# A mixture-of-experts loop in 39 tiles of 256 rows, two groups of units per PSUM bank, weights split in pieces of 1024, the down projection adding into one accumulator

## The chip, the cores and the metric

The kernel runs on one core of a Trainium2 chip. The metric is the device time of one execution in microseconds (us), lower is better. TensorE does the matmuls, ScalarE and VectorE the elementwise work, GpSimd (POOL) the gate arithmetic and the indirect DMAs, SyncE (SP) issues the other DMAs.

## The reference

One transformer layer on x of 16 x 256 x 256 (batch, token, channel) in float32: banded self attention, cross attention with 77 more keys, each with a residual and a layer norm, then a feed-forward part with 8 experts. Only the last is touched. Each token goes to its two best experts:

```
logits = einsum('bth,eh->bte', x, router_w) + router_b
topv, topi = top_k(logits, 2)
gates = softmax(topv, axis=-1)
for e in range(8):                       # gate_w, up_w, down_w: one of each per expert
    w = sum(gates * (topi == e), axis=-1)
    h = silu(einsum('bth,fh->btf', x, gw)) * einsum('bth,fh->btf', x, uw)     # f: 1024 units
    acc = acc + einsum('btf,hf->bth', h, dw) * w[..., None]
x = layernorm(x + acc)
```

## The kernel before

Four stages stand one behind another: `project_first`, `attention` twice, `experts`, `finish`. The cross attention scatters each token's normalised row, with its token number, expert and gates, into a buffer `xs` in memory, sorted by expert, and writes the residual to `sum`. `experts` then works through `xs` in tiles of `TM` = 384 rows, `NTILE` = 29 of them. That number is fixed: it is the most that 8192 routed rows can need when each of the 8 experts pads its own to full tiles. A table computed at the start gives each tile its expert and its first row; tiles past the last full one work on spare rows. Each tile does all of the work, whatever it holds:

- SP (`load`) loads the expert's gate and up weights (`gu_raw`, 1 MB each, two sets), the tile's rows (`xs`), and the down weights (`wd_raw`, 1 MB, one set).
- float32 numbers are multiplied as a high and a low part: hi x hi, hi x lo and lo x hi. ScalarE casts the high part (`gu_hi`, `x_hi`, `h_hi`, `wd[..., 0]`), VectorE subtracts it to get the low part (`gu_lo`, `x_lo`, `h_lo`, `wd[..., 1]`).
- TensorE (`tile`) goes over the 8 groups `m` of 128 units: 12 matmuls each, six into a gate bank and six into an up bank, 384 columns wide, the two pairs of banks in turn. Then `turn` transposes the next tile's rows, and the down projection follows, one block `t` of 128 rows after another: for each `m` a matmul of 512 columns (h_hi against both parts of the weights, into the two halves of a bank) and one of 256 (h_lo).
- ScalarE makes silu of the gate bank, VectorE multiplies it with the up bank to `h`, both split `h`, and in between both split the next tile's gate and up weights piece by piece (`gu_part`), then its rows (`x_part`) and down weights (`wd_part`, `WDQ` = 4 pieces).
- The two halves of a down bank are joined and scaled by the gate: ScalarE makes `cross` from the second half, VectorE adds the first (`y`).
- POOL (`gates`, `add`) computes the gates of the next tile and adds `y` to `sum` by an indirect DMA per block of 128 rows. The adds of a tile start only when those of the tile before have landed.

All engines run their own instruction streams in the order of the code and wait on semaphores. `steps` runs the body twice written out, then as a loop over pairs of tiles, then once more. TensorE's order in a tile is fixed by its `tile`, and that of ScalarE and VectorE by theirs.

Of the kernel before, what the change touches and what calls it, by code (L numbers as in the profile page):

```python
# [7 lines left out]
B, N, C, H, D = 16, 256, 256, 16, 16  # L8
# [12 lines left out]
TM = 384  # L21
TMT = TM // P
WDQ = 4
# [1147 lines left out]
def experts(nc, hbm, kept):  # L1171
# [8 lines left out]
    with ctx:  # L1180
# [20 lines left out]
        silu = sb("silu", [P, 2, TM])  # L1201
        h = sb("h", [P, 2, TM])
        h_hi, h_lo = sb("h_hi", [P, FM, TM], fp32r), sb("h_lo", [P, FM, TM], fp32r)
        cross = sb("cross", [P, 2, C])
# [16 lines left out]
        y_bank = [bank(f"y{i}") for i in range(2)]  # L1221
        t_bank = [bank(f"t{i}") for i in range(2)]
# [9 lines left out]
        y_filled, cross_ready, y_ready = sem("y_filled"), sem("cross_ready"), sem("y_ready")  # L1232
# [10 lines left out]

        def y_place(st, t):

            return (t + st.par * TMT) % 2

        @block.sync
        def _(sp):
# [17 lines left out]
            def load(st):  # L1267
# [3 lines left out]
                if st.since(2):  # L1271
                    sp.wait_ge(gu_split, st.s * FM - FM)
# [21 lines left out]
        def _(pe):  # L1294
            def turn(st):
                pe.wait_ge(xs_loaded[st.par], st.half * 16 + 16)
                for k in range(KT):
                    for t in range(TMT):
                        last = nc.tensor.transpose(t_bank[k][:, t * P:(t + 1) * P],
# [5 lines left out]
            def tile(st):  # L1305
                pe.wait_ge(x_split, st.s + 1)
                for m in range(FM):
                    if st.since(1) or m >= 2:
                        pe.wait_ge(h_ready, st.s * FM + (m - 1))
                    pe.wait_ge(gu_split, st.s * FM + (m + 1))  # L1310
                    for i, out in enumerate((g_bank, u_bank)):
                        for k in range(KT):
                            hi, lo = (a[:, i, k, m * P:(m + 1) * P] for a in (gu_hi, gu_lo))
                            nc.tensor.matmul(out[m % 2][:, 0:TM], hi, x_hi[:, k], start=(k == 0), stop=False)  # L1314
                            nc.tensor.matmul(out[m % 2][:, 0:TM], hi, x_lo[:, k], start=False, stop=False)  # L1315
                            last = nc.tensor.matmul(out[m % 2][:, 0:TM], lo, x_hi[:, k], start=False,  # L1316
                                                    stop=(k == KT - 1))
                    last.then_inc(gu_filled, 1)
# [3 lines left out]
                for t in range(TMT):  # L1322
                    if st.since(1) or t >= 2:
                        pe.wait_ge(y_ready, st.s * TMT + (t - 1))
                    out = y_bank[y_place(st, t)]
                    for m in range(FM):
                        if t == 0:
                            pe.wait_ge(h_split, st.s * FM + (m + 1))
# [429 lines left out]
```

## Time and profile before

| | |
|---|---|
| runs | 1799.72, 1802.8 and 1808.16 us, median 1802.8 |
| the profiled execution | 1801.36 us, its span from first to last instruction 1799.5 us |
| TensorE matmul / weight load busy | 1606.7 us (89%) / 1251.8 us (70%) |
| VectorE busy | 1189.2 us (66%) |
| ScalarE busy | 951.5 us (53%) |
| POOL busy | 412.3 us (23%) |
| mean granted TensorE clock | 0.950 |
| DMA | 278.12 MB, 155 GB/s on the mean |

The profile is one execution. PE is TensorE's matmuls, PEld its weight loads, DVE VectorE, ACT ScalarE. A granted clock of 1.00 is 2.4 GHz and 0.50 is 1.2 GHz. A matmul's start is recorded and its end modelled, so that busy times of matmuls overlap; what one costs in a stream is read from start to start. A busy share over the whole span mixes the attention stages, which the change leaves alone, with the expert stage.

### The profile page before, as it was taken

Reading aid. Unit: us, or ns where it says so; the run is one execution under the profiler, and the core shown is the slowest. Engines: PE = TensorE matmul, PEld = TensorE weight load, DVE = VectorE, ACT = ScalarE, POOL = GpSimd, SP = SyncE. Lnnn points to the kernel's source line nnn. Section 1 sums busy time; section 2 is a strip of 40 time slices with the busy share of each in tenths; the row PEclk is TensorE's granted clock in tenths of the full one; section 3 lists DMA queues with packets and bytes.
Section 4 is the critical chain, followed back from the end, with each engine's and each line's share of the span. In section 5 each row is a group of like instructions: output and inputs, shape, how many; then the busy total and the mean of one; then the engine's idle time right before and its main releaser. Section 6 shows DMA issues by size and latency. Waiting matters only on the chain. (4 is left out here: it accounts for less than half of the span.)

```text
span 1799.5 us, 37137 instructions
## 1 busy us (share of the span) xinstructions
PE 1606.7 (89%) x11278; PEld 1251.8 (70%) x11278; DVE 1189.2 (66%) x3321; ACT 951.5 (53%) x2250; POOL 412.3 (23%) x574
## 2 busy tenths in 40 slices
PE   6867999999779899999993899999999999999990
PEld 5745777777524444444442899999999999999990
DVE  2435666666367687787773777677777777777764
ACT  3432444444324445555553567666666766666654
POOL 2000232222201121221221222322322232222310
PEclk9987999999959899999996899999999999999995
DMA  8997889999715554545621834543554454455416
GB/s 220 266 249 140 186 179 191 197 200 197 190 38 150 144 130 119 141 120 122 144 74 52 298 122 149 175 149 117 172 168 124 145 175 154 120 164 175 117 12 195
DMA packets 223489, 278.12 MB, mean 155 GB/s; under 512 B 53184, under 2 KB 183744, under 8 KB 212288
## 3 DMA queue, kind: packets, MB, share of 16 engines
q1 hardware_dynamic: 205984, 255.04, 52.2%
q0 software_dynamic: 15600, 19.93, 5.5%
q10 hardware_dynamic: 1840, 2.35, 0.4%
q8 instruction: 34, 0.56, 0.1%
q14 instruction: 31, 0.25, 0.0%
HBM read 196.13 MB, written 80.33 MB: 154 GB/s over the span
## 5 line engine op out<-in xcount | busy, mean ns | idle before, releaser
L888 DVE TENSOR_REDUCE c_nm<-c_sm 128x1 f32<-128x333 f32 x512 | 245.5, 490 | 98.7 <-PE c_sm L539 93.8
L1333 PE MATMUL e_y<-e_wd,e_h_hi 128*128 128x512 f32 x696 | 252.5, 402 | 1.7
L784 ACT ACTIVATE c_pm<-c_st 128x512 f32<-128x512 f32 x256 | 139.4, 598 | 207.2 <-PE c_st L561 206.9
L1517 POOL DMA_INDIRECT scratch_sum<-e_y,e_home x87 | 137.7, 1582 | 347.3 <-DVE e_y L1479 320.8
L1465 DVE TENSOR_TENSOR e_h<-e_u,e_silu 128x384 f32<-128x384 f32 x232 | 129.4, 558 | 103.4 <-ACT e_silu L1375 103.4
L539 PE MATMUL c_sm<-ks,qs 96*128 96x333 bf16 x512 | 165.3, 331 | 24.9 <-DVE c_nm L888 11.9
L1375 ACT ACTIVATE e_silu<-e_g 128x384 f32<-128x384 f32 x232 | 113.9, 491 | 138.7 <-PE e_u L1316 138.7
L1437 DVE TENSOR_TENSOR e_gu_lo<-gu_raw,e_gu_hi 128x256 fp32r<-128x256 f32 x464 | 176.8, 423 | 8.3
L1336 PE MATMUL e_y<-e_wd,e_h_lo 128*128 128x256 f32 x696 | 181.6, 281 | 0.0
L1348 ACT CAST e_gu_hi<-gu_raw 128x256 fp32r<-128x256 f32 x464 | 162.6, 403 | 15.0 <-PEq L345 15.0
L1314 PE MATMUL e_g<-e_x_hi,e_gu_hi 128*128 128x384 f32 x464 | 156.5, 337 | 2.0 <-DVE e_x_lo L1450 2.0
L1315 PE MATMUL e_g<-e_x_lo,e_gu_hi 128*128 128x384 f32 x464 | 156.2, 337 | 0.0
L1316 PE MATMUL e_u<-e_x_hi,e_gu_lo 128*128 128x384 f32 x464 | 156.2, 337 | 0.0
L1314 PE MATMUL e_u<-e_x_hi,e_gu_hi 128*128 128x384 f32 x464 | 156.2, 337 | 0.0
L1316 PE MATMUL e_g<-e_x_hi,e_gu_lo 128*128 128x384 f32 x464 | 156.2, 337 | 0.0
L1315 PE MATMUL e_u<-e_x_lo,e_gu_hi 128*128 128x384 f32 x464 | 156.2, 337 | 0.0
L1333 PEld LDWEIGHTS e_y<-e_wd,e_h_hi 128*128 128x128 f32 x696 | 128.8, 188 | 33.8 <-DVE e_y L1479 10.6
L539 PEld LDWEIGHTS c_sm<-ks,qs 96*128 96x128 bf16 x512 | 51.4, 101 | 132.4 <-DVE c_nm L888 73.1
L891 DVE TENSOR_REDUCE b_nm<-b_sm 128x2 f32<-128x272 f32 x256 | 107.7, 430 | 52.0 <-PE b_sm L545 48.5
L784 ACT ACTIVATE b_pm<-b_st 128x272 f32<-128x272 f32 x256 | 92.5, 396 | 86.6 <-PE b_st L567 83.1
L1336 PEld LDWEIGHTS e_y<-e_wd,e_h_lo 128*128 128x128 f32 x696 | 130.8, 188 | 5.3 <-DVE e_h_lo L1470 0.2
L1470 DVE TENSOR_TENSOR e_h_lo<-e_h,e_h_hi 128x384 fp32r<-128x384 f32 x232 | 127.8, 551 | 4.6 <-ACT e_h_hi L1379 4.6
(200 smaller groups left out, 3390.8 us busy)
## 6 DMA issues: line engine op xcount, KB each, us to landing
gu_raw<-in_wg SPq DMA_DIRECT2D x29, 1024.0 KB, 7.3
gu_raw<-in_wu SPq DMA_DIRECT2D x29, 1024.0 KB, 10.1
wd_raw<-in_wd SPq DMA_DIRECT2D x29, 1024.0 KB, 4.8
va<-scratch_v SPq DMA_DIRECT2D x32, 512.0 KB, 6.8
qs<-scratch_q SPq DMA_DIRECT2D x64, 192.0 KB, 3.1
e_xs<-scratch_xs SPq DMA_DIRECT2D x29, 390.0 KB, 11.0
scratch_v<-a_vo SPq DMA_DIRECT2D x16, 512.0 KB, 5.8
qs<-scratch_q SPq DMA_DIRECT2D x64, 128.0 KB, 3.0
```

Of the source, the lines that this page charges most:

```text
L539: last = nc.tensor.matmul(out[:, 0:NK], qs[0:ROWS, st.par, h, t * P:(t + 1) * P], ks[0:ROWS, st.par, h, 0:NK], start=True, stop=True)
L784: nc.scalar.activation(pm[:, g % 2, h % HU], st_bank[e][:, 0:wide], ACT.Exp, scale=SCALE).then_inc(st_drained, 1)
L888: nc.vector.reduce_max(nm[:, st.par, n // TT, n % TT:n % TT + 1], sm_bank[n % 2][:, 0:NK], AX.X, negate=True).then_inc(sm_drained, 1)
L1314: nc.tensor.matmul(out[m % 2][:, 0:TM], hi, x_hi[:, k], start=(k == 0), stop=False)
L1315: nc.tensor.matmul(out[m % 2][:, 0:TM], hi, x_lo[:, k], start=False, stop=False)
L1316: last = nc.tensor.matmul(out[m % 2][:, 0:TM], lo, x_hi[:, k], start=False, stop=(k == KT - 1))
L1333: last = nc.tensor.matmul(out[:], hi, wd[:, st.par, m].rearrange("p a n -> p (a n)"), start=(m == 0), stop=(m == FM - 1))
L1336: nc.tensor.matmul(out[:, 0:C], lo, wd[:, st.par, m, 0], start=False, stop=False)
L1348: last = nc.scalar.copy(gu_hi[:, i, :, m * P:(m + 1) * P], gu_raw[:, st.par, i, :, m * P:(m + 1) * P])
L1437: last = nc.vector.tensor_tensor(gu_lo[:, i, :, cut], gu_raw[:, st.par, i, :, cut], gu_hi[:, i, :, cut], ALU.subtract)
L1465: nc.vector.tensor_tensor(h[:, m % 2], u_bank[m % 2][:, 0:TM], silu[:, m % 2], ALU.mult).then_inc(h_ready, 1)
L1517: pool.indirect_dma_start(out=hbm["sum"], out_offset=bass.IndirectOffsetOnAxis(ap=home[:, st.par, t:t + 1], axis=0), in_=y[:, st.par, t], ...
```

## The change

A tile has 256 rows, two blocks of 128, so `NTILE` becomes 39. A bank of 512 float32 now holds the results of two groups of 128 units side by side (`MM` = 2): TensorE, ScalarE and VectorE go over 4 double groups `g` (`MP` = 4) in place of 8 groups. Silu, the product and the split of `h` are over 512 elements; a piece of gate and up weights is 2 x 2 x 256 = 1024 elements in one instruction, where it was two of 256; a piece of down weights is 1024 where it was 512. `gu_filled` is now counted once when the gate bank is full and once when the up bank is. The rows turned fit in one bank, `t_bank`. In the down projection the two blocks alternate within each `m`, each with its own bank, and all three products add into the same 256 columns; `cross` and VectorE's part in `y` are gone, and ScalarE writes `y`, for which it now waits for `added`.

```diff
-TM = 384
+TM = 256
-WDQ = 4
+WDQ = 2
+MM = 2
+MP = FM // MM
...
-                for m in range(FM):
-                    if st.since(1) or m >= 2:
-                        pe.wait_ge(h_ready, st.s * FM + (m - 1))
-                    pe.wait_ge(gu_split, st.s * FM + (m + 1))
-                    for i, out in enumerate((g_bank, u_bank)):
-                        for k in range(KT):
-                            hi, lo = (a[:, i, k, m * P:(m + 1) * P] for a in (gu_hi, gu_lo))
-                            nc.tensor.matmul(out[m % 2][:, 0:TM], hi, x_hi[:, k], start=(k == 0), stop=False)
...
+                for g in range(MP):
+                    if st.since(1) or g >= 2:
+                        pe.wait_ge(h_ready, st.s * MP + (g - 1))
+                    pe.wait_ge(gu_split, st.s * MP + (g + 1))
+                    for i, bank in enumerate((g_bank, u_bank)):
+                        for j in range(MM):
+                            out, m = bank[g % 2][:, j * TM:(j + 1) * TM], g * MM + j
+                            for k in range(KT):
+                                hi, lo = (a[:, i, k, m * P:(m + 1) * P] for a in (gu_hi, gu_lo))
+                                nc.tensor.matmul(out, hi, x_hi[:, k], start=(k == 0), stop=False)
+                                nc.tensor.matmul(out, hi, x_lo[:, k], start=False, stop=False)
+                                last = nc.tensor.matmul(out, lo, x_hi[:, k], start=False, stop=(k == KT - 1))
+                        last.then_inc(gu_filled, 1)
...
+                if st.since(1):
+                    pe.wait_ge(y_ready, st.s * TMT)
+                for g in range(MP):
+                    pe.wait_ge(h_split, st.s * MP + (g + 1))
+                    for m in range(g * MM, (g + 1) * MM):
+                        for t in range(TMT):
+                            hi, lo = (a[:, m, t * P:(t + 1) * P] for a in (h_hi, h_lo))
+                            out = y_bank[t][:, 0:C]
+                            nc.tensor.matmul(out, hi, wd[:, st.par, m, 0], start=(m == 0), stop=False)
+                            nc.tensor.matmul(out, hi, wd[:, st.par, m, 1], start=False, stop=False)
+                            last = nc.tensor.matmul(out, lo, wd[:, st.par, m, 0], start=False, stop=(m == FM - 1))
...
             first = Step(0, 0, 0, 0, 0)
-            for m in range(FM):
-                gu_part(first, m)
-            x_part(first)
+            for g in range(MP):
+                gu_part(first, g)
+                if g == 0:
+                    x_part(first)
...
+                for g in range(MP):
+                    act.wait_ge(gu_filled, st.s * (2 * MP) + (2 * g + 1))
+                    if st.since(1) or g >= 2:
+                        act.wait_ge(h_ready, st.s * MP + (g - 1))
+                    nc.scalar.activation(silu[:, g % 2].rearrange("p m t -> p (m t)"), g_bank[g % 2][:], ACT.Silu
+                                         ).then_inc(silu_ready, 1)
                     if st.before(NTILE - 1):
-                        gu_part(following(st), m)
-                    act.wait_ge(h_ready, st.s * FM + (m + 1))
-                    nc.scalar.copy(h_hi[:, m], h[:, m % 2]).then_inc(h_high, 1)
+                        act.wait_ge(gu_filled, st.s * (2 * MP) + (2 * g + 2))
+                        gu_part(following(st), g)
+                    act.wait_ge(h_ready, st.s * MP + (g + 1))
+                    nc.scalar.copy(h_hi[:, g * MM:(g + 1) * MM], h[:, g % 2]).then_inc(h_high, 1)
...
+                if st.since(2):
+                    act.wait_ge(added, st.s * (TMT * 16) - TMT * 16)
                 for t in range(TMT):
                     act.wait_ge(y_filled, st.s * TMT + (t + 1))
-                    nc.scalar.activation(cross[:, y_place(st, t)], y_bank[y_place(st, t)][:, C:], ACT.Identity,
-                                         scale=gate[:, st.par, t:t + 1]).then_inc(cross_ready, 1)
+                    nc.scalar.activation(y[:, st.par, t], y_bank[t][:, 0:C], ACT.Identity,
+                                         scale=gate[:, st.par, t:t + 1]).then_inc(y_ready, 1)
```

On TensorE, at the end of a turn and the start of the down projection, the kernel before has these rows (an instruction's line, what it writes and reads, its shape, its waits):

```order
L1299 MATMUL e_t<-consts,e_xs 128x128 x5
L1333 MATMUL e_y<-e_wd,e_h_hi 128x512 [waits e_h_split,e_wd_split]
L1336 MATMUL e_y<-e_wd,e_h_lo 128x256
L1333 MATMUL e_y<-e_wd,e_h_hi 128x512 [waits e_h_split]
L1336 MATMUL e_y<-e_wd,e_h_lo 128x256
```

And the changed kernel in the same place:

```order
L1296 MATMUL e_t<-consts,e_xs 128x128 x3
L1328 MATMUL e_y<-e_wd,e_h_hi 128x256 [waits e_h_split,e_wd_split]
L1329 MATMUL e_y<-e_wd,e_h_hi 128x256
L1330 MATMUL e_y<-e_wd,e_h_lo 128x256
L1328 MATMUL e_y<-e_wd,e_h_hi 128x256
```

The matmul of 512 columns has become two of 256 with the same weights, each with a weight load of its own, and the wait for `h_split` stands before every twelfth matmul.

On ScalarE, within a tile, a group of the kernel before reads:

```order
L1375 ACTIVATE e_silu<-e_g 128x384 [waits e_h_ready,e_gu_filled]
L1348 CAST e_gu_hi<-gu_raw 128x2x128 x2
L1379 CAST e_h_hi<-e_h 128x384 [waits e_h_ready]
```

And a double group of the changed kernel:

```order
L1368 ACTIVATE e_silu<-e_g 128x512 [waits e_h_ready,e_gu_filled]
L1343 CAST e_gu_hi<-gu_raw 128x4x256 [waits e_gu_filled]
L1374 CAST e_h_hi<-e_h 128x512 [waits e_h_ready]
```

The cast of the next tile's weights has got a wait for the group's up bank, and the cast of `h` stands behind it.

## Rows read from the trace of the kernel before

**Rows 1.** Windows, the middle of the expert stage: busy time of each engine.

```profile
core 0: us, PE busy (x) PEld busy (x) DVE busy (x) ACT busy (x) POOL busy (x), PEclk, DMA share, GB/s
1016.43:1722.16 705.73, 704.12 (x4052) 666.90 (x4050) 514.85 (x1109) 458.90 (x1107) 195.78 (x245) 1.00 0.48 151
```

**Rows 2.** Timeline, start and end of the stage: start us, us, instruction, count.

```profile
994.03 1.54 PE L1299 MATMUL e_t<-consts,e_xs 128*128 128x128 f32 x6 [23.48 <-DMA e_xs<-scratch_xs]
995.61 0.86 ACT L1360 CAST e_x_hi<-e_t 128x384 fp32r<-128x384 f32 x2 [5.68 <-PE e_t L1299]
996.51 1.02 DVE L1450 TENSOR_TENSOR e_x_lo<-e_t,e_x_hi 128x384 fp32r<-128x384 f32 x2 [0.93 <-ACT e_x_hi L1360]
997.58 0.69 PE L1314 MATMUL e_g<-e_x_hi,e_gu_hi 128*128 128x384 f32 x1 [2.01 <-DVE e_x_lo L1450]
...
1016.43 0.82 PE L1299 MATMUL e_t<-consts,e_xs 128*128 128x128 f32 x6
...
1722.16 0.82 PE L1299 MATMUL e_t<-consts,e_xs 128*128 128x128 f32 x6
...
1756.53 0.40 PE L1333 MATMUL e_y<-e_wd,e_h_hi 128*128 128x512 f32 x1
1758.71 1.57 POOL L1517 DMA_INDIRECT scratch_sum<-e_y,e_home  x1 [1.25 <-DVE e_y L1479]
```

**Rows 3.** Timeline of TensorE's matmuls, a turn and the down projection behind it.

```profile
1304.55 0.82 PE L1299 MATMUL e_t<-consts,e_xs 128*128 128x128 f32 x6
1305.12 0.48 PE L1333 MATMUL e_y<-e_wd,e_h_hi 128*128 128x512 f32 x1
1305.44 0.28 PE L1336 MATMUL e_y<-e_wd,e_h_lo 128*128 128x256 f32 x1
1305.56 0.40 PE L1333 MATMUL e_y<-e_wd,e_h_hi 128*128 128x512 f32 x1
1305.79 0.28 PE L1336 MATMUL e_y<-e_wd,e_h_lo 128*128 128x256 f32 x1
...
1307.56 0.40 PE L1336 MATMUL e_y<-e_wd,e_h_lo 128*128 128x256 f32 x2
1307.80 0.63 PE L1333 MATMUL e_y<-e_wd,e_h_hi 128*128 128x512 f32 x2
```

**Rows 4.** Timeline of TensorE's weight loads, in the same down projection.

```profile
1305.44 0.19 PEld L1333 LDWEIGHTS e_y<-e_wd,e_h_hi 128*128 128x128 f32 x1
```

**Rows 5.** Groups, 1016.43 to 1722.16: count, busy us, mean ns, idle before, releaser.

```profile
L1437 DVE TENSOR_TENSOR e_gu_lo<-gu_raw,e_gu_hi 128x256 fp32r<-128x256 f32 x433 | 165.6, 424 | 8.0
L1348 ACT CAST e_gu_hi<-gu_raw 128x256 fp32r<-128x256 f32 x432 | 152.0, 403 | 0.0
L1465 DVE TENSOR_TENSOR e_h<-e_u,e_silu 128x384 f32<-128x384 f32 x216 | 120.4, 558 | 94.7 <-ACT e_silu L1375 94.7
L1333 PEld LDWEIGHTS e_y<-e_wd,e_h_hi 128*128 128x128 f32 x648 | 119.9, 188 | 31.8 <-DVE e_y L1479 10.2
L1379 ACT CAST e_h_hi<-e_h 128x384 fp32r<-128x384 f32 x216 | 111.1, 514 | 7.6
L1375 ACT ACTIVATE e_silu<-e_g 128x384 f32<-128x384 f32 x216 | 106.1, 491 | 128.5 <-PE e_u L1316 128.5
L1444 DVE TENSOR_TENSOR e_wd<-wd_raw,e_wd 128x512 fp32r<-128x512 f32 x108 | 67.1, 683 | 0.0
L1354 ACT CAST e_wd<-wd_raw 128x512 fp32r<-128x512 f32 x108 | 59.2, 629 | 0.0
L1387 ACT ACTIVATE e_cross<-e_y,e_gate 128x256 f32<-128x256 f32 x81 | 38.7, 477 | 110.7 <-PE e_y L1333 110.7
```

**Rows 6.** Windows, one tile's burst of loads (columns as in rows 1).

```profile
1310.60:1321.00 10.40, 10.35 (x59) 9.68 (x58) 4.89 (x11) 4.66 (x12) 4.75 (x3) 1.00 0.93 312
```

**Rows 7.** The page's DMA issues: KB each, us to landing.

```profile
gu_raw<-in_wu SPq DMA_DIRECT2D x29, 1024.0 KB, 10.1
```

**Rows 8.** Timeline of POOL, last add of a tile and the gates.

```profile
1315.89 1.56 POOL L1517 DMA_INDIRECT scratch_sum<-e_y,e_home  x1 [0.65 <-issue]
1323.89 0.32 POOL L1497 COPY e_home<-e_xs 128x3 uint32<-128x3 uint32 x1 [6.44 <-DMA scratch_sum<-e_y,e_home]
...
1326.05 0.29 POOL L1504 TENSOR_TENSOR e_gate<-e_gate,e_xs 128x3 f32<-128x3 f32 x1
```

More of the change, by code:

```diff
@@ L1220, in experts @@
         u_bank = [bank(f"u{i}") for i in range(2)]
-        y_bank = [bank(f"y{i}") for i in range(2)]
-        t_bank = [bank(f"t{i}") for i in range(2)]
+        y_bank = [bank(f"y{i}") for i in range(TMT)]
+        t_bank = bank("t")
         map_ready, first_padded, padded = sem("map_ready"), sem("first_padded"), sem("padded")
@@ L1298, in turn @@
                     for t in range(TMT):
[L1299 removed]
+                        last = nc.tensor.transpose(t_bank[:, k * TM + t * P:k * TM + (t + 1) * P],
                                                    xs[:, st.par, t, k * P:(k + 1) * P], const[:, IDENT:IDENT + P])
@@ L1321, in tile @@
                 pe.wait_ge(wd_split, st.s * WDQ + WDQ)
[L1322 to L1325, printed above, removed]
-                    for m in range(FM):
-                        if t == 0:
-                            pe.wait_ge(h_split, st.s * FM + (m + 1))
-                        hi, lo = (a[:, m, t * P:(t + 1) * P] for a in (h_hi, h_lo))
-                        for high in (True, False) if m < FM - 1 else (False, True):
-                            if high:
-                                last = nc.tensor.matmul(out[:], hi, wd[:, st.par, m].rearrange("p a n -> p (a n)"),
-                                                        start=(m == 0), stop=(m == FM - 1))
-                            else:
-                                nc.tensor.matmul(out[:, 0:C], lo, wd[:, st.par, m, 0], start=False, stop=False)
-                    last.then_inc(y_filled, 1)
+                if st.since(1):
[9 more added lines that the diff above has]
+                            last = nc.tensor.matmul(out, lo, wd[:, st.par, m, 0], start=False, stop=(m == FM - 1))
+                            if m == FM - 1:
+                                last.then_inc(y_filled, 1)
             steps(pe, tile, total=NTILE, front=2, back=1)
@@ L1448, in x_part @@
                 dve.wait_ge(x_high, st.s + 1)
-                for k in range(KT):
-                    last = nc.vector.tensor_tensor(x_lo[:, k], t_bank[k][:, 0:TM], x_hi[:, k], ALU.subtract)
-                last.then_inc(x_split, 1)
+                nc.vector.tensor_tensor(x_lo[:].rearrange("p k t -> p (k t)"), t_bank[:],
+                                        x_hi[:].rearrange("p k t -> p (k t)"), ALU.subtract).then_inc(x_split, 1)
             first = Step(0, 0, 0, 0, 0)
-            for m in range(FM):
-                gu_part(first, m)
-            x_part(first)
+            for g in range(MP):
+                gu_part(first, g)
+                if g == 0:
+                    x_part(first)
             for q in range(WDQ):
```

73 lines of the change are left out of this document (25 added, 48 removed).

## The prediction

> **What bounds the kernel now.** I read the windows first: in the long middle of the expert stage TensorE is at full granted clock and busy 704 of 706 us, while VectorE has 514.85 us, ScalarE 458.90 us and the DMA engines a share of 0.48 [rows 1]. So this stage is paced by TensorE. A matmul's end is modelled, so from here on I use start times. The turns (the transposes that open the second half of each tile) stand once per tile: 27 periods between 1016.43 and 1722.16, 26.14 us each [rows 2]. The whole matmul stretch runs from 997.58 to 1756.93, 759.35 us. 29 tiles of 26.14 are 758.0; the last has no turn (-0.57); so the first tile costs some 1.9 us more than a later one, which I keep as it is. TensorE idles before almost nothing: of the waits only the third accumulator's (VectorE's y, 10.2 us over 27 tiles, 0.38 per tile) shows [rows 5]. Nothing outside this stage is touched, so the forecast is a new period times a new count.
>
> **The tile count.** (8192 + 8 x 383) // 384 = 29 tiles, or 11,136 padded rows; (8192 + 8 x 255) // 256 = 39 tiles, or 9,984. The loop does the same work in each tile whatever it holds: 10.3% fewer rows pass the matmuls, and 34% more often all of one expert's weights are loaded and split.
>
> **TensorE's new period.** Before, a tile has 96 matmuls of 384 columns, 24 of 512 and 24 of 256, and six turns: 55,296 columns. After, it has 144 matmuls of 256 columns and four turns: 36,864. What must be found is the start-to-start time of a 256-column matmul that carries its own weight load. The kernel has them: one starts at 1305.44 and its successor at 1305.56; where two stand together, three starts span 0.24 us, from 1307.56 to 1307.80 [rows 3]. So 0.12 by the direct reading. The other bound is the share by columns: 26.14 less turn (0.57), stall (0.38) and late first matmul (0.09) is 25.10 us, 0.454 ns per column, 0.116 for 256. I take 0.119, near the direct reading. The period is then 144 x 0.119 = 17.14, four turns at 0.095 (six take 0.57) = 0.38, and the late first matmul behind them (0.32 in place of 0.23, so 0.09) [rows 3]: 17.61 us. The stall of 0.38 goes, since both accumulators are now filled side by side and drained within 1 us, 12 us before they are wanted.
>
> The Trainium skill, in "TensorE: Matmul & The Clock Gate", section Back-to-back issue gap, gives N / 2.4 + 2.5 ns, which is 109 ns for 256 columns; by it 5,616 matmuls would take 55 us less than my sum and the kernel would come to 1676. The trace does not bear it out: the same formula gives 216 ns for 512 columns, and rows 3 have 230 to 240.
>
> **Weight splits on ScalarE and VectorE.** These grow in number of tiles, not per tile, and are merged: 16 casts and 16 subtractions of 256 elements become four each of 1024, and the four of 512 on the down weights become two of 1024. No row shows 1024 elements. ScalarE takes 403, 514 and 629 ns for 256, 384 and 512 [rows 5]: 0.883 ns an element and 177 fixed, so 1.08 us. VectorE takes 424 and 683 for 256 and 512: 1.20 us. Upper bound: four times the short ones, 1.61 and 1.70. The 384-wide work of the hidden layer becomes 512-wide: product 0.69 (from 558), h_lo 0.68, silu 0.60 (from 491), h_hi 0.63. VectorE per tile: 4 x 1.20 + 2 x 1.20 + 4 x 0.69 + 4 x 0.68 + 0.69 for x = 13.4 us, where it has 19.1 now (514.85 / 27), and y is no longer its work. ScalarE: 6 x 1.08 + 4 x 0.60 + 4 x 0.63 + 0.6 + 2 x 0.48 = 13.0, from 17.0. Both are under 17.6, so both stay hidden.
>
> **The new waits within a tile.** A group of TensorE is 24 matmuls, 2.86 us. VectorE has 0.69 + 1.20 + 0.68 = 2.57 us in it, ScalarE 2.31. ScalarE now waits for both halves of the group before it casts the next weights, and behind that cast stands h_hi, and behind VectorE's subtraction h_lo. After the last group's end this is 1.08 + 1.20 + 0.68 and about 0.1 of handoffs, 3.1 us. TensorE wants the last h_lo after the turn and three of four groups of the down projection: 0.38 + 0.09 + 36 x 0.119 = 4.75. Slack 1.7 us. x_lo follows 0.7 later, 3.8 of the 6.1 us. The down weights' split ends at about 6.2, just as the next tile starts, and VectorE's next product is due 2.9 after that. So I charge nothing; with that cover gone each excess us costs 39.
>
> **Loads and adds.** SP's queue still issues a burst of 3 MB of weights and the rows per tile once the split of the down weights is over. In the burst the DMA engines are busy 0.93 of 10.4 us [rows 6], and the last weight load lands 10.1 us after issue [rows 7]: it fits 17.6. Per tile the share is 0.48 x 26.14 = 12.5 us, so at most 0.71 of the new period. On POOL, the serial part of a tile is handoff 0.8, first add 1.9, from the second add's issue to its landing 8.0, gates 2.45 [rows 8]: 13.2 of 17.6, slack 4.4. ScalarE's new wait for the adds of two tiles earlier is for something landed 6 us before.
>
> **Start and end.** The first turn to the first matmul is 3.55 us; four transposes for six (1.54 us, 0.2 each, so -0.4), one cast for two (0.86 to 0.6) and one subtraction for two (1.02 to 0.7) save 1.0 [rows 2]. The weights' further splits now stand behind x there, but a group of matmuls lasts at least 2.86 us, and one cast and subtraction 2.3. At the end, before: two operations of 0.48, a handoff of 0.8, one add of 1.6 behind the last matmul. After: y of the first half starts 0.36 earlier, but two adds are then issued in a row: 0.9 + 1.9 + 1.6 = 4.4, where it was 3.35 [rows 2]: +1.0.
>
> **Sum.** 39 x 17.61 = 686.8, less the missing last turn 0.5, plus the first tile's 1.9: 688.2, which is 71.1 under 759.35; start -1.0, end +1.0. From the profiled execution's 1801.4 that is 1730; the median of the runs is 1.4 above that execution, so 1731.
>
> **Rivals.**
> - *Weight loads bind (slower).* There are 148 x 39 = 5,772 of them, for 4,350, each recorded with 188 ns [rows 5]. They already overlap: two loads in 0.35 us, 0.176 each. If the narrow matmul is quick only because a wide one stands next to it, a pure stream runs between 0.12 and 0.176; half-way, 0.148, the tile takes 21.8 us and the kernel 1893. It decides from 0.1317 on: (26.14 x 29 / 39 - 0.47) / 144. Against it: the load stamped 1305.44 [rows 4] starts with the narrow matmul of the same stamp and its own matmul starts at 1305.56, so a load needs no more than 0.12; and the pair at 1307.56 keeps that pace. Chance 0.06.
>  The Trainium skill speaks for this rival: "Perfetto Trace Analysis", section Identifying the Most-Contended Engine, takes the busy share of the weight loads as the measure of how near TensorE is to its limit. Here that is 666.90 of 705.73 us, 94%; taken literally, 1.33 times the loads at 0.94 would make the stretch 953 us and the kernel 1995.
> - *Adds or loads land late.* If landing goes from 8.0 to 13.5 in denser traffic, POOL's loop takes 18.7, and the kernel 1773; in proportion to the DMA share (0.71 / 0.48) it would be 11.9 and still hidden. Chance 0.08.
> - *ScalarE and VectorE pace the tile.* With the upper bounds a group needs 0.69 + 1.70 + 0.68 = 3.07 on VectorE against 2.86, 0.6 late by the last group, the chain behind it 4.1 of 4.75: just uncovered, 0.2 a tile, 1738. Chance 0.04.
> - *Matmuls run at the pace by columns or below* (0.116 and less): 1714 or less. Inside my own case.
>
> **How the numbers follow.** My case, TensorE paced at 0.116 to 0.122, has 0.80: 0.116 gives 1714, 0.122 gives 1748. Late landings and the side engines 0.12, all faster than before; loads binding 0.06; the rest 0.02 no change. Late landings can reach past the break-even of 19.4 us a tile (landing over 14), for which I put 0.01 more on slower. The range reaches from 1712 to 1760. About 0.5% (9 us) is what can be told from no change: faster 0.91, same 0.02, slower 0.07.
>
> **What would show it.** Turns 17.6 us apart, 37 times; narrow matmuls 0.119 apart in all of the stretch; granted clock 1.00; no wait of TensorE on h_lo, x_lo or y; a cast of 1024 in 1.1 us, a subtraction in 1.2; POOL still waiting for a landing and then for y. I am wrong if the pitch of the pure 256 stream is above 0.13, or if TensorE shows a wait of over 1 us in each tile.

## The result, and the profile after

The changed kernel takes 1730.0 us, the median of 4 runs (1724.1 to 1732.6), where the kernel before has 1801.8 (1799.7 to 1808.2): a ratio of 0.959, 95% interval 0.956 to 0.963. Predicted were 1731, between 1712 and 1760. Five later runs of the same kernel gave 1723.1 (1719.3 to 1726.3), ratio 0.954 (0.952 to 0.957). Part of that spread is in stages that the change does not touch: in the profiles of before, of after and of the experiments, VectorE's first instruction of the expert stage stands anywhere between 984.6 and 995.5 us. So below I compare the period of a tile as well as the total.

The windows of 36 tiles in the middle of the stage, from one turn to another (to compare with [rows 1]):

```profile
core 0: us, PE busy (x) PEld busy (x) DVE busy (x) ACT busy (x) POOL busy (x), PEclk, DMA share, GB/s
1031.78:1660.34 628.56, 628.56 (x5330) 628.56 (x5329) 460.74 (x541) 416.97 (x612) 257.38 (x257) 1.00 0.64 207
```

TensorE has no idle time, at full granted clock (the level of 2.4 GHz). Per tile VectorE has 12.8 us, ScalarE 11.6 and POOL 7.1. POOL is the surprise: with two adds per tile it is as busy as with three in [rows 1] (195.78 / 27 = 7.25).

The timeline of the start, of two later turns and of the end (as in [rows 2]):

```profile
996.72 1.11 PE L1296 MATMUL e_t<-consts,e_xs 128*128 128x128 f32 x4 [22.26 <-DMA e_xs<-scratch_xs]
999.24 0.58 PE L1313 MATMUL e_g<-e_x_hi,e_gu_hi 128*128 128x256 f32 x1 [1.40 <-DVE e_x_lo L1444]
...
1031.78 0.60 PE L1296 MATMUL e_t<-consts,e_xs 128*128 128x128 f32 x4
...
1660.34 0.60 PE L1296 MATMUL e_t<-consts,e_xs 128*128 128x128 f32 x4
...
1683.44 0.28 PE L1330 MATMUL e_y<-e_wd,e_h_lo 128*128 128x256 f32 x1
1683.48 0.84 ACT L1384 ACTIVATE e_y<-e_y,e_gate 128x256 f32<-128x256 f32 x2 [4.13 <-PE e_y L1330]
1684.80 1.56 POOL L1507 DMA_INDIRECT scratch_sum<-e_y,e_home  x1 [13.70 <-ACT e_y L1384]
1686.67 1.54 POOL L1507 DMA_INDIRECT scratch_sum<-e_y,e_home  x1 [0.31 <-issue]
```

From 1031.78 to 1660.34 are 36 periods, 17.46 us each. The matmul stretch goes from 999.24 to 1683.72, 684.5 us, 74.9 less than before. Of the first turn to the first matmul 2.52 us are left, 1.03 less; behind the last matmul stand 4.5 us, 1.1 more. The profiled execution took 1729.0 us, 72.4 less than before's 1801.4: the stretch's 74.9 and the start's 1.0, less the end's 1.1 and 2.7 by which the first turn comes later (994.03 in [rows 2]), which belong to the stages ahead.

The first tile is a special case. The window of its first 24 matmuls, and the timeline of the turn behind its gate and up matmuls, first in this profile, then in that of the later runs of the same kernel:

```profile
999.24:1004.52 5.28, 5.28 (x24) 5.28 (x25) 5.08 (x5) 5.25 (x7) 0.00 (x0) 0.50 0.97 293
```

```profile
1014.13 0.66 PE L1296 MATMUL e_t<-consts,e_xs 128*128 128x128 f32 x4 [0.82 <-DMA e_xs<-scratch_xs]
```

```profile
1009.92 0.66 PE L1296 MATMUL e_t<-consts,e_xs 128*128 128x128 f32 x4 [2.20 <-DMA e_xs<-scratch_xs]
```

Behind a wait of 22.26 us for the first rows TensorE starts at a granted clock of 0.50 (the level of 1.2 GHz), 0.22 us a matmul, and then it waits for the second tile's rows. In the later profile the full clock comes 3.3 us behind the first matmul in place of 5.7, the matmuls are done 1.1 us sooner, and the wait is 1.4 us longer: in both, the turn stands 14.9 to 15.2 us behind the first matmul, where 96 matmuls at the later pace take 11.3. In the kernel before no such wait shows: 18.85 us pass there, and the rows are in.

The timeline of TensorE's matmuls across a turn (as [rows 3]):

```profile
1310.90 0.28 PE L1314 MATMUL e_u<-e_x_lo,e_gu_hi 128*128 128x256 f32 x1
1311.02 0.28 PE L1315 MATMUL e_u<-e_x_hi,e_gu_lo 128*128 128x256 f32 x1
1311.14 0.60 PE L1296 MATMUL e_t<-consts,e_xs 128*128 128x128 f32 x4
1311.50 0.37 PE L1328 MATMUL e_y<-e_wd,e_h_hi 128*128 128x256 f32 x1
1311.70 0.28 PE L1329 MATMUL e_y<-e_wd,e_h_hi 128*128 128x256 f32 x1
1311.82 0.28 PE L1330 MATMUL e_y<-e_wd,e_h_lo 128*128 128x256 f32 x1
1311.94 0.29 PE L1328 MATMUL e_y<-e_wd,e_h_hi 128*128 128x256 f32 x1
```

The starts of gate and up are 0.1174 us apart, in every tile from 1030 to 1640 and for all three products alike; those of the down projection 0.1218 in the mean, the late first one (0.20) among them. So 96 x 0.1174 + 48 x 0.1218 = 17.12, and 0.36 from the turn to the next start.

The groups of the same stretch (1010 to 1660; columns of [rows 5]):

```profile
L1433 DVE TENSOR_TENSOR e_gu_lo<-gu_raw,e_gu_hi 128x1024 fp32r<-128x1024 f32 x150 | 183.9, 1226 | 46.4 <-ACT e_gu_hi L1343 46.4
L1343 ACT CAST e_gu_hi<-gu_raw 128x1024 fp32r<-128x1024 f32 x149 | 156.3, 1049 | 111.2 <-PE e_u L1315 111.2
```

The waits, 1010 to 1690 (engine, what waits, for what: us in total, times, longest):

```profile
POOL e_home L1487 <- DMA scratch_sum<-e_y,e_home: 290.2, 37, 9.3
DVE e_h L1461 <- PE e_u L1315: 130.1, 41, 3.4
ACT e_gu_hi L1343 <- PE e_u L1315: 111.9, 150, 0.8
POOL scratch_sum L1507 <- ACT e_y L1384: 86.6, 38, 13.7
```

VectorE and ScalarE both wait for TensorE, and in no answer of this view does TensorE wait for `h_lo`, `x_lo` or `y`; the only wait of its own in the stretch is the one for rows (`e_xs`) at the second turn, 0.8 us, shown above.

The timeline of POOL from one tile's last add to the next tile's first (as [rows 8]):

```profile
1302.90 1.56 POOL L1507 DMA_INDIRECT scratch_sum<-e_y,e_home  x1 [0.30 <-issue]
1312.70 0.99 POOL L1487 COPY e_home<-e_xs 128x2 uint32<-128x2 uint32 x1 [8.24 <-DMA scratch_sum<-e_y,e_home]
1313.64 0.66 POOL L1488 COPY e_here<-e_expf 128x1 f32 x1
1314.47 2.80 POOL L1490 TENSOR_SCALAR e_gate<-e_xs,e_here 128x1 f32<-128x1 f32 x2 [0.18 <-POOL e_here L1488]
1317.42 0.20 POOL L1494 TENSOR_TENSOR e_gate<-e_gate,e_xs 128x2 f32<-128x2 f32 x1
1318.42 1.63 POOL L1507 DMA_INDIRECT scratch_sum<-e_y,e_home  x1 [0.80 <-ACT e_y L1384]
```

From the add's issue to the landing are 9.8 us here, and the gates take 4.9, for 8.0 and 2.45 in [rows 8]. The add then stands 0.80 us idle, which is the handoff from ScalarE: in this tile POOL's slack is gone. Over all adds the page's median from issue to landing is 9.6 us, where the kernel before has 9.0, so that the landing grew less than these two tiles suggest.

### The profile page after: what moved, and what is told of

Read it like the earlier page. It is cut to its first block and busy times, and to the rows that moved or that the text cites. A ratio compares the mean times of both kernels' runs of the same rounds, so it can differ in the third digit from the quotient of the medians.

```text
span 1727.2 us, 39236 instructions
## 1 busy us (share of the span) xinstructions
PE 1537.3 (89%) x12700; PEld 1218.9 (71%) x12700; DVE 1136.3 (66%) x2717; ACT 911.6 (53%) x1724; POOL 473.9 (27%) x586
## 5 line engine op out<-in xcount | busy, mean ns | idle before, releaser
L1343 ACT CAST e_gu_hi<-gu_raw 128x1024 fp32r<-128x1024 f32 x156 | 163.4, 1049 | 127.4 <-PE e_u L1315 112.5
L1433 DVE TENSOR_TENSOR e_gu_lo<-gu_raw,e_gu_hi 128x1024 fp32r<-128x1024 f32 x156 | 191.0, 1226 | 47.2 <-ACT e_gu_hi L1343 47.2
L1328 PE MATMUL e_y<-e_wd,e_h_hi 128*128 128x256 f32 x624 | 179.6, 288 | 0.0
L1313 PE MATMUL e_g<-e_x_hi,e_gu_hi 128*128 128x256 f32 x624 | 175.5, 281 | 1.4 <-DVE e_x_lo L1444 1.4
L1314 PE MATMUL e_u<-e_x_lo,e_gu_hi 128*128 128x256 f32 x624 | 175.2, 281 | 0.0
L1314 PE MATMUL e_g<-e_x_lo,e_gu_hi 128*128 128x256 f32 x624 | 175.2, 281 | 0.0
L1315 PE MATMUL e_g<-e_x_hi,e_gu_lo 128*128 128x256 f32 x624 | 175.1, 281 | 0.0
L1313 PE MATMUL e_u<-e_x_hi,e_gu_hi 128*128 128x256 f32 x624 | 175.1, 281 | 0.0
L1315 PE MATMUL e_u<-e_x_hi,e_gu_lo 128*128 128x256 f32 x624 | 175.0, 281 | 0.0
L1329 PE MATMUL e_y<-e_wd,e_h_hi 128*128 128x256 f32 x624 | 175.0, 280 | 0.0
L1313 PEld LDWEIGHTS e_g<-e_x_hi,e_gu_hi 128*128 128x128 f32 x624 | 118.0, 189 | 1.8 <-DVE e_x_lo L1444 1.8
```

Of the source, the lines that this page charges most:

```text
L1313: nc.tensor.matmul(out, hi, x_hi[:, k], start=(k == 0), stop=False)
L1314: nc.tensor.matmul(out, hi, x_lo[:, k], start=False, stop=False)
L1315: last = nc.tensor.matmul(out, lo, x_hi[:, k], start=False, stop=(k == KT - 1))
L1328: nc.tensor.matmul(out, hi, wd[:, st.par, m, 0], start=(m == 0), stop=False)
L1329: nc.tensor.matmul(out, hi, wd[:, st.par, m, 1], start=False, stop=False)
L1343: nc.scalar.copy(gu_hi[:, :, :, cut], gu_raw[:, st.par, :, :, cut]).then_inc(gu_high, 1)
```

## The experiments

Theory at the outset: the gain is the tile count (10.3% fewer padded rows) at a TensorE pace that a 256-column stream holds; the doubled groups, the long pieces and the one accumulator are hidden and worth next to nothing. The rival: they carry part of the gain, and a 256-column stream is held back by its weight loads.

**The changed kernel again.** No edit; it is the measure for the rest.

> The changed kernel itself once more, so that the others of this call have it on the same chip. 1724 to 1733 us by every theory, turns 17.46 us apart. The attention part of the profiled run began the expert stage 3.8 us later than before; if that is only run to run, it will not be there again.

Measured: 1723.1 us, as above, and a period of 17.46, as in the first profile.

**Rows alone.** The kernel before with a smaller tile and nothing else:

```diff
-TM = 384
+TM = 256
```

> The kernel before with tiles of 256 rows and nothing else: one group of 128 units per bank, weight casts of 256 elements, two accumulator halves, cross and y as before. My theory (the gain is 1152 fewer padded rows at TensorE's pace): a tile is 96 matmuls at 0.118, 16 pairs at 0.352, a turn of 0.47 and 0.09, 17.5 us, so 1730 us, within 6 of the changed kernel. Rival (the pairing and the merged pieces are what makes room on VectorE): a group is 1.42 us on TensorE, but 1.57 on VectorE (0.60 + 0.68 + 0.77 between starts now, less 0.13 for each of the two operations on h), and it has 16.8 us of work per tile, so TensorE waits for h_lo or x_lo and the tile takes 18.0 or more: 1750 us and above.

Measured: 1729.8 us (1729.0 to 1734.2), ratio 0.959 (0.957 to 0.961); period 17.57. Its windows:

```profile
1030.00:1640.00 610.00, 610.00 (x4581) 583.58 (x4579) 534.34 (x1387) 497.81 (x1388) 187.03 (x245) 1.00 0.64 209
```

Even with all the small pieces, VectorE has 534 of 610 us, and no wait of TensorE is listed. This one line of code has all of the gain but some 0.1 us per tile, which stands at the start of a group: the first matmul of the fourth group takes 0.215 us to the next in place of 0.119, in nearly every tile. It may be a handoff that comes just late; no run here shows whose. In total, against the same-code runs of 1730 and 1723 it is 0 to 7 us behind, at the edge of what can be told.

**One group per bank.** The changed kernel with the groups single again (pieces of 512):

```diff
-MM = 2
+MM = 1
```

> The changed kernel with one group of 128 units per bank (MM = 1): 8 groups of 12 matmuls, silu, product and h splits over 256 elements, pieces of gate and up weights of 512 in one instruction. My theory: TensorE has the same 144 matmuls, 1730 us, no wait. Rival (the handoffs bind in a group of 1.42 us: 0.42 + 0.68 + 0.42 = 1.5 on VectorE): 1740 us or more, with waits of TensorE on h_ready or h_split.

Measured: 1727.7 us (1725.4 to 1733.6), ratio 0.958 (0.955 to 0.960), period 17.46, the same as the changed kernel. The pairing takes 39 us of 610 off VectorE (486.05, for 446.87 in the later profile of the changed kernel, window 1030 to 1640) and nothing off the time.

**Small weight pieces.** The changed kernel with gate and up weights split in pieces of 256 again:

```diff
-                nc.scalar.copy(gu_hi[:, :, :, cut], gu_raw[:, st.par, :, :, cut]).then_inc(gu_high, 1)
+                for j in range(MM):
+                    for i in range(2):
+                        cut = slice((g * MM + j) * P, (g * MM + j + 1) * P)
+                        last = nc.scalar.copy(gu_hi[:, i, :, cut], gu_raw[:, st.par, i, :, cut])
+                last.then_inc(gu_high, 1)
```

and the same for the subtraction on VectorE.

> The changed kernel with the gate and up weights' casts and subtractions in pieces of 256 elements again, four for each of 1024. VectorE then has 0.61 + 4 x 0.38 + 0.60 = 2.7 us per double group of 2.83, and TensorE stays unaffected: 1730 us. POOL's gate operations, which took 1.1 us each on the mean beside 0.58 before, fall back to about 0.6 if it is the length of VectorE's instructions that they wait for; they stay at 1.1 if it is VectorE's share of busy time.

Measured: 1728.3 us (1725.5 to 1728.9), ratio 0.958 (0.956 to 0.960), period 17.47: again no difference. But POOL's gates change. The groups on POOL, 1030 to 1640, of the changed kernel:

```profile
L1490 POOL TENSOR_SCALAR e_gate<-e_xs,e_here 128x1 f32<-128x1 f32 x70 | 77.0, 1105 | 6.2 <-POOL e_here L1488 6.2
```

and of the one with small pieces:

```profile
L1498 POOL TENSOR_SCALAR e_gate<-e_xs,e_here 128x1 f32<-128x1 f32 x70 | 54.6, 785 | 6.2 <-POOL e_here L1496 6.2
```

The same instruction of one element takes 1105 ns on the mean in the changed kernel (1210 in its later profile), 785 with pieces of 256, 663 in the run with rows alone; the profile before has 583 for it over 1016 to 1722. But the length of the gate and up pieces does not order these means: with one group per bank, in pieces of 512, it is 624. A mean hides two cases. In the changed kernel's profiles single ones take from 0.35 us to 2.4 us. VectorE beside the two gate instructions of the POOL timeline above (1314.47), and the summary of these two (ns: shortest, median, longest):

```profile
1314.77 2.35 DVE L1439 TENSOR_TENSOR e_wd<-wd_raw,e_wd 128x1024 fp32r<-128x1024 f32 x2
```

```profile
L1490 POOL TENSOR_SCALAR e_gate<-e_xs,e_here x2: 377/1404/2432, 1314.5 to 1314.8; 128x1 f32<-128x1 f32 x2
```

The first took 377 ns. The second started at 1314.84, just after the first of two subtractions on the down weights had started (1314.77), and ended at 1317.27, just after the second had ended (1317.12). So what an instruction on POOL takes depends on which VectorE instruction it falls beside. The Trainium skill, in "SBUF — State Buffer", section Who interferes with whom, has a mechanism for it: GpSimd shares a port pair with VectorE, a VectorE operation on two tensors that both lie in SBUF contends with GpSimd's reads, and the one that holds the pair keeps it for its whole instruction. These subtractions have both inputs in SBUF, and the trace agrees with the direction; but the delay here is 2.1 us, of two subtractions of 1.2, and not of one. No run here isolated the port.

**More gates on POOL.** Two spare instructions like the gates', each tile, to take away the rest of POOL's slack:

```diff
+        spare = sb("spare", [P, 2, TMT])
...
+                for t in range(TMT):
+                    nc.gpsimd.tensor_scalar(spare[:, st.par, t:t + 1], xs[:, st.par, t, AT_EXPERT:AT_EXPERT + 1],
+                                            here[:, st.par], xs[:, st.par, t, AT_MORE:AT_MORE + 1],
+                                            ALU.is_equal, ALU.mult)
```

> The changed kernel with two more gate operations on POOL per tile, writing to a spare place. POOL idles 2.0 us per tile on the mean before it issues an add, and the two take about 2.2 us: if that idle time is the true slack, TensorE shows almost nothing (y has two sets, so a late add delays only through the wait for adds two tiles earlier): 1730 to 1740 us. If POOL's loop is already the bound in some tiles, each adds up to 2 us: 1760 us or more.

Measured: 1715.4 us (1714.8 to 1718.4), ratio 0.951 (0.949 to 0.954), period 17.19. All expectations missed: more work made it faster. The waits on POOL, 1030 to 1640:

```profile
POOL e_home L1488 <- DMA scratch_sum<-e_y,e_home: 273.9, 36, 8.4
POOL scratch_sum L1512 <- issue: 24.2, 54, 1.5
POOL scratch_sum L1512 <- POOL e_gate L1499: 11.7, 18, 0.7
```

No add is listed as waiting for ScalarE any more: POOL itself is late in every tile, and TensorE does not notice, so a little lateness there costs nothing. What made TensorE faster is either POOL's work or the place of `spare` in memory, which shifts all that is allocated behind it (by 32 bytes a partition, if each allocation is rounded up to 32).

**Moved by 32 bytes.** The changed kernel with an unused tile in front of `x_hi`, and no more work:

```diff
+        pad = sb("pad", [P, 8])
         x_hi, x_lo = sb("x_hi", [P, KT, TM], fp32r), sb("x_lo", [P, KT, TM], fp32r)
```

> The changed kernel with an unused tile of 32 bytes a partition ahead of x_hi, and no other difference: x_hi, x_lo, h_hi and h_lo then begin at a multiple of 64 bytes, as they do in the kernel before and in the run with more gate operations, and not 32 past one. The run with more gate operations took 1715 us, with matmuls 0.1166 and 0.1155 to 0.121 apart in place of 0.118 and 0.120. Theory address: it is the place of the matmuls' operands that gave these 10 us: 1714 to 1717 us, period 17.0 to 17.2. Rival (the extra work on POOL moved something in time, the gates' place in the tile or the loads'): 1723 to 1730 us, period 17.46.

Measured: 1715.1 us (1714.4 to 1720.9), ratio 0.952 (0.950 to 0.954), period 17.19, as with the spare gates. It is the addresses: nothing else differs from the changed kernel. Nor is it the chip, for the kernel before, run beside each of these, took 1804.2 us with the later runs of the changed kernel, 1804.4 with the spare gates and 1803.6 here. This is also the fastest version that I have, ahead of both kernels. The windows of 36 tiles, five turns, and a piece of the timeline from one of the quicker tiles:

```profile
1028.09:1647.05 618.96, 618.96 (x5331) 618.96 (x5330) 460.21 (x541) 417.05 (x612) 269.77 (x257) 1.00 0.65 210
```

```profile
1028.09 0.60 PE L1297 MATMUL e_t<-consts,e_xs 128*128 128x128 f32 x4
...
1045.08 0.60 PE L1297 MATMUL e_t<-consts,e_xs 128*128 128x128 f32 x4
...
1062.47 0.60 PE L1297 MATMUL e_t<-consts,e_xs 128*128 128x128 f32 x4
...
1079.67 0.60 PE L1297 MATMUL e_t<-consts,e_xs 128*128 128x128 f32 x4
...
1096.86 0.60 PE L1297 MATMUL e_t<-consts,e_xs 128*128 128x128 f32 x4
```

```profile
1310.08 0.28 PE L1315 MATMUL e_g<-e_x_lo,e_gu_hi 128*128 128x256 f32 x1
1310.19 0.28 PE L1316 MATMUL e_g<-e_x_hi,e_gu_lo 128*128 128x256 f32 x1
1310.31 0.28 PE L1314 MATMUL e_g<-e_x_hi,e_gu_hi 128*128 128x256 f32 x1
```

618.96 / 36 = 17.19; the clock is the same 1.00 and the instructions are the same. But not every matmul starts sooner. The turns are 16.99, 17.39, 17.20 and 17.19 us apart, and this cycle of four tiles repeats to the end, in the run with the spare gates too. Within it the pace has two levels. Gate and up run 0.1135 apart in one tile of four and 0.1178 in the other three (0.1174 in every tile of the changed kernel); the down projection 0.1152 in half of the tiles and 0.1196 in the others (0.1218). Most of the gain is thus in the down projection: 0.0044 x 48 = 0.21 us of the 0.27 per tile. By the order and sizes of the kernel's allocations, each rounded up to 32 bytes, `x_hi` and `h_hi` of the changed kernel begin 32 bytes past a multiple of 64, and here at one. The pad also moves `silu`, `h`, `y` and all that is allocated behind them.

**The x parts moved alone.** To see whether being at a multiple of 64 bytes is the point, and for which operand, `h_hi` and `h_lo` get a pad of their own, which puts them back to 32 past one:

```diff
+        pad = sb("pad", [P, 8])
         x_hi, x_lo = sb("x_hi", [P, KT, TM], fp32r), sb("x_lo", [P, KT, TM], fp32r)
...
+        pad2 = sb("pad2", [P, 8])
         h_hi, h_lo = sb("h_hi", [P, FM, TM], fp32r), sb("h_lo", [P, FM, TM], fp32r)
```

> The changed kernel with x_hi and x_lo at a multiple of 64 bytes and h_hi and h_lo still 32 past one. If both kinds of operand count, the gate and up matmuls (moving x) run 0.1166 apart and the down ones (loading h as weights) stay at 0.120: period 17.3, 1721 us. If only the loaded operand counts, nothing changes: 17.46, 1723 to 1730 us. If only the moving operand counts: 17.1, 1715 us.

Measured: 1724.2 us (1723.0 to 1732.3), ratio 0.956 (0.954 to 0.958), period 17.38: between the two (17.46 and 17.19), nearer the slow one. None of the three expectations fits: the time lies where the second put it, the period and the pitches do not. Gate and up, whose moving operand now lies at a multiple of 64, run 0.1178 apart in every tile, the slower level of the run before this, which is no faster than the changed kernel (0.1174); the down projection runs at 0.1191 in the mean (0.1218), though `h_hi` is as far past a multiple of 64 as there. So the rule is not simply that one.

**The kernel before, moved.** The same pad in the kernel before, whose `x_hi` and `h_hi` are at multiples of 64 (by the same count of the allocations) and so leave them:

```diff
+        pad = sb("pad", [P, 8])
         x_hi, x_lo = sb("x_hi", [P, KT, TM], fp32r), sb("x_lo", [P, KT, TM], fp32r)
```

> The kernel before with the same unused 32 bytes ahead of x_hi, so that its x and h parts lie 32 past a multiple of 64. Theory address: its matmuls slow down too; weight loads of h from 0.119 to 0.12 and the 384-wide ones a little, +0.1 to +0.4 us a tile, 1806 to 1816 us. Rival (no effect of the address): 1803 us, period 26.13.

Measured: 1802.3 us (1800.0 to 1808.5), ratio 1.0004 (0.999 to 1.002). No effect on the time. Its profile has a period of 26.05 us for 26.14, since none of its tiles runs gate and up at the slower of the two paces (0.1767) that the profile before shows; the runs do not confirm a gain. With 384 columns leaving the multiples of 64 costs nothing, and a general rule on 64 bytes falls.

**One accumulator in the kernel before.** The 512-column product cut in two of 256 that add into one half; `cross` and VectorE's part in `y` are gone:

```diff
-                            if high:
-                                last = nc.tensor.matmul(out[:], hi, wd[:, st.par, m].rearrange("p a n -> p (a n)"),
-                                                        start=(m == 0), stop=(m == FM - 1))
+                        nc.tensor.matmul(out[:, 0:C], hi, wd[:, st.par, m, 0], start=(m == 0), stop=False)
+                        nc.tensor.matmul(out[:, 0:C], hi, wd[:, st.par, m, 1], start=False, stop=False)
```

> The kernel before (384 rows, 29 tiles) with only the down projection changed: three matmuls of 256 into one accumulator half, ScalarE writes y, VectorE has no part in it. My theory: the stall of 0.38 us per tile on the third accumulator goes (y is ready 0.5 us earlier), and 24 triples at 0.360 for pairs at 0.352 cost 0.19: 29 x -0.19 is -5 us, 1796 us. Rival (this part is a gain of its own, because VectorE is relieved): 1785 us or less.

Measured: 1803.3 us (1801.1 to 1806.0, 12 runs), ratio 0.9993 (0.998 to 1.001), period 26.10 for 26.14. The wait on `y` went, as expected, and nothing came of it. The gate and up matmuls, whose code did not change, now stand further apart. The timeline of the kernel with one accumulator:

```profile
1320.73 0.34 PE L1314 MATMUL e_g<-e_x_hi,e_gu_hi 128*128 128x384 f32 x1
1320.90 0.34 PE L1315 MATMUL e_g<-e_x_lo,e_gu_hi 128*128 128x384 f32 x1
1321.08 0.34 PE L1316 MATMUL e_g<-e_x_hi,e_gu_lo 128*128 128x384 f32 x1
1321.26 0.34 PE L1314 MATMUL e_u<-e_x_hi,e_gu_hi 128*128 128x384 f32 x1
```

Three in 0.53 us, 0.1767 apart in every tile, for 0.1743 in the mean before. That is 96 x 0.0024 = 0.23 us of the 0.38 in question. About 0.1 more goes to the down projection: 72 matmuls 0.119 apart, the late first one among them (8.6 us, where 24 pairs of 0.35 and the late 0.09 make 8.5 in [rows 3]). The kernel before already has two paces in gate and up, 0.1733 in some tiles and 0.1767 in others; with one accumulator all tiles run at the slower one. What picks the pace is open.

**Two halves in the changed kernel.** The other way round (the wide product, and its `cross`): 512 and 256 columns in the down projection, and `y` on VectorE again:

```diff
-                            nc.tensor.matmul(out, hi, wd[:, st.par, m, 0], start=(m == 0), stop=False)
-                            nc.tensor.matmul(out, hi, wd[:, st.par, m, 1], start=False, stop=False)
+                                    last = nc.tensor.matmul(y_bank[t][:], hi,
+                                                            wd[:, st.par, m].rearrange("p a n -> p (a n)"),
+                                                            start=(m == 0), stop=(m == FM - 1))
```

> The changed kernel with the down projection again as a matmul of 512 columns and one of 256, two accumulator halves, cross on ScalarE and y on VectorE. By the pitches read so far (0.352 us for a 512 and a 256, 0.360 for three of 256) 16 pairs save 0.13 us a tile: 1725 us. Rival: y is ready 0.6 us later and VectorE has 1 us more, POOL's loop has only some 2 us to spare, so that it takes the end of the tile: 1730 us or more.

Measured: 1725.9 us (1722.8 to 1729.7), ratio 0.956 (0.953 to 0.958), period 17.44. I expected 0.13 us per tile less and got 0.02. The down projection did get shorter by about 0.16, but gate and up, again with unchanged code, went from 0.1174 to 0.1187 apart, 0.12 a tile. So the one accumulator is neither a gain nor a loss that can be told.

**Four more tiles.** `NTILE` is raised by 4, and the extra tiles work on spare rows:

```diff
-NTILE = (2 * B * N + NE * (TM - 1)) // TM
+NTILE = (2 * B * N + NE * (TM - 1)) // TM + 4
```

> The changed kernel with 43 tiles in place of 39: the four more work on spare rows, the output is the same. My theory, time goes by the number of tiles at 17.46 us each: +70, 1799 us. Rival (a tile costs less where its rows are spare, or part of the gain lies elsewhere than in the loop): less than +60.

Measured: 1800.5 us (1794.6 to 1805.8), ratio 0.998 (0.997 to 1.000), period 17.49. Against the changed kernel's 1723 to 1730 that is 70 to 77 us for four tiles, 17.6 to 19.3 each. The profiles are closer: from the first to the last matmul's start are 755.2 us (996.54 to 1751.74), 71.0 more than in the changed kernel's first profile, 17.75 a tile. The stage is paid by the tile.

**128 columns.** Each gate and up matmul cut into two halves, the same weights loaded for each:

```diff
-                            for k in range(KT):
-                                hi, lo = (a[:, i, k, m * P:(m + 1) * P] for a in (gu_hi, gu_lo))
-                                nc.tensor.matmul(out, hi, x_hi[:, k], start=(k == 0), stop=False)
+                            for c in range(2):
+                                part, cols = out[:, c * P:(c + 1) * P], slice(c * P, (c + 1) * P)
+                                for k in range(KT):
+                                    hi, lo = (a[:, i, k, m * P:(m + 1) * P] for a in (gu_hi, gu_lo))
+                                    nc.tensor.matmul(part, hi, x_hi[:, k, cols], start=(k == 0), stop=False)
```

> The changed kernel with each gate and up matmul cut into two of 128 columns: the same columns, 96 more matmuls and weight loads per tile. It measures the pace of the weight loads. If a load needs 0.107 to 0.118 (so that 256 columns just cover it), 192 of them take 20.5 to 22.7 and the tile 27 to 29 us: 2100 to 2180 us. If it needs the 0.095 of a turn, the tile is 24.5 us: 2003 us. If loads are no limit and only columns count, 1730 us.

Measured, one run: 2143.2 us beside 1802.1 for the kernel before; period 27.61. Its timeline:

```profile
1200.09 0.28 PE L1315 MATMUL e_g<-e_x_hi,e_gu_hi 128*128 128x128 f32 x1
1200.20 0.27 PE L1316 MATMUL e_g<-e_x_lo,e_gu_hi 128*128 128x128 f32 x1
1200.31 0.28 PE L1317 MATMUL e_g<-e_x_hi,e_gu_lo 128*128 128x128 f32 x1
1200.42 0.27 PE L1315 MATMUL e_g<-e_x_hi,e_gu_hi 128*128 128x128 f32 x1
```

Half the columns take 0.1114 us in the mean of every tile where the whole takes 0.1174. So these matmuls, each with its own weight load, start at best every 0.11 us or so when they are narrow, and 256 columns stand just above that floor. It lies where the expectation put it for a binding load, but no run had 128 columns without a load for each, so that it is the load and not another cost per matmul is argued. It is no floor for every load either: the four transposes of a turn, each with a load, take 0.36 us, 0.09 each.

## Why the prediction came out right, point by point

**A new period times a new count: held.** Rows alone give the gain, four more tiles take as much as four periods, and in the windows of the kernels with 256 rows TensorE is busy without a gap (610.00 of 610).

**The pace: the row read was good, the period 1% too high.** Measured are 0.1174 for gate and up and 0.1218 for the down projection, 0.1189 in the mean, where I took 0.119. Yet the period is 17.46, not 17.61, since I counted the late first matmul behind the turn (0.09) apart from it, which the down projection's mean already holds, and the stretch from the turn to the first start is 0.36.

**The first tile: wrong in size.** The stretch took 684.5 us for 688.2, and that is the difference of two misses. 39 periods were put 5.9 us too high. The first tile, which I kept at 1.9 above a later one, costs 4.1 (684.5 + 0.5 - 39 x 17.46). It is shorter now, and the second tile's rows land too late for it: The prediction asked whether the loads fit a period, and not whether they fit the first tile. The changed kernel's two profiles show this wait, 0.8 and 2.2 us, that of before does not. For the later tiles the loads did fit: the DMA share is 0.64 where I allowed 0.71.

**Start and end: held.** -1.0 and +1.0 were predicted, -1.03 and +1.1 measured.

**The total is better than its parts, by luck.** The profiled execution came within 1 us of 1730 because the stages ahead ran 2.7 us longer in it, which covered the stretch's 3.7. The later median, 1723, has less of that cover. The range that I gave holds both.

**Stall and new waits: held.** No wait of TensorE on `y`, `h_lo` or `x_lo`; its groups are 24 x 0.1174 = 2.8 us, and VectorE and ScalarE both wait for it. That the stall's 0.38 us was gained is not shown: in the kernel before with one accumulator the stall went and the period stayed.

**Splits: held.** A cast of 1024 takes 1.05 (1.08 predicted from the fixed part and the slope of [rows 5]), a subtraction 1.23 (1.20). VectorE has 12.8 us per tile for 13.4, ScalarE 11.6 for 13.0.

**POOL's slack: wrong in size.** I gave its loop 13.2 of 17.6 us with durations of [rows 8]. Both terms that I carried over grew: the landing to 9.8 in the tile shown, the gates to 4.9, because one of them stood beside two of VectorE's long subtractions. The adds of the 37 tiles wait 72.9 us for `y` (1010 to 1680), 2.0 per tile, of which 0.8 is the handoff. It did not matter, and the spare gates showed that a little more would not either.

**Weight loads bind: false at 256 columns.** The pitch never came near 0.1317. The Trainium skill's busy share of the weight loads ("Perfetto Trace Analysis", Identifying the Most-Contended Engine), which it names beside the share of peak arithmetic, would by my estimate have given 1995: the loads' busy share went from 94% to 100%, and TensorE starts a matmul every 0.119 us with recorded loads of 0.19, so that share, made of overlapping spans, is not the distance to the limit. With 128 columns the share reads the same 800 of 800 us (1240 to 2040), and there the pace is at the floor of 0.111.

**The formula for the gap: not reached.** The 109 ns for 256 columns are below every mean measured here: the quickest tiles of the moved kernel have 0.1135 in gate and up. I had also taken the formula for more than it is. The Trainium skill ("TensorE: Matmul & The Clock Gate", Back-to-back issue gap) gives it for an isolated matmul and says itself that it comes out too low for few columns in a stream where each matmul has a weight load, and too high for many. The first agrees with the 0.1114 at 128 columns here (the formula gives 56 ns); the second does not, for 512 columns take 0.23 us, where the formula gives 216 ns.

## What to carry to other kernels

Where TensorE paces a loop over padded tiles, count padded rows first: a smaller tile paid 4% here with one constant changed, and merging instructions of engines that wait for TensorE paid nothing. Narrower matmuls nearly keep the time per column (0.454 ns at 384 columns, 0.459 at 256) as long as they take more than the floor per matmul, 0.111 us here; below it the time per column rises (the tile went from 17.46 to 27.61 us at 128). Look at the first tile apart: what hides behind a long tile may not hide behind a short one. Once an engine is at 100%, try the same kernel with its operands 32 bytes further on.

## What was not expected of the hardware

Addresses in SBUF change TensorE's pace: 32 bytes of padding in front of `x_hi` took the period from 17.46 to 17.19 us and the kernel from 1723 or 1730 to 1715 (two kernels, with and without extra POOL work, agree within 0.3 us). With the `x` parts moved alone it is 17.38, and with 384 columns the time does not change, so which address matters, and why, stays open.

The pace of unchanged matmuls is no noise. It takes fixed levels, each held for all gate and up matmuls of a tile to within some 3 ns, with no wait beside it. At 384 columns they are 0.1733 and 0.1767, changing from tile to tile in the kernel before and always the slower in the one with one accumulator, which is 96 x 0.0024 = 0.23 us of the 0.38 per tile that it should have gained. At 256 columns gate and up have 0.1135 and 0.1178 in the moved kernel, in a cycle of four tiles. A single pair of rows can therefore come from a tile of the other level. What selects the level no run shows.

A one-element instruction on POOL takes 0.35 to 2.4 us according to what VectorE does at the time.
